# Input transfers on two queues, fewer products on zeros, and the output product moved behind the last down product

**Profiler page.** How to read it: one execution, slowest core, us unless ns; L and a number is a source line. 1 busy time by engine, 2 the same in 40 slices (tenths; PEclk the granted TensorE clock), 3 DMA queues, 4 the chain that set the end, 5 groups by cost and what they waited for, 6 DMA issues and landing times.

```text
span 82.3 us, 1766 instructions; the slowest of 8 cores (81.5 to 82.3 us)
## 1 busy us (share of the span) xinstructions
PE 76.9 (93%) x651; PEld 61.1 (74%) x651; DVE 50.2 (61%) x125; ACT 50.1 (61%) x105; POOL 42.8 (52%) x46
## 2 busy tenths in 40 slices
PE   3999999999999999998999999999999999999900
PEld 1333577888658998896897897698969798989700
DVE  0088632849988759749848749575856491462060
ACT  4100389955356979599499399679797592132110
POOL 3038379999509945961941603991489025070000
PEclk9999999999999999999999999999999999999999
DMA  1978999999999999999610000000000000000001
GB/s 15 296 153 258 340 288 324 307 344 350 329 322 335 304 350 343 342 297 333 251 56 0 0 0 0 0 8 0 0 0 0 8 0 0 8 0 0 0 0 64
DMA packets 4439, 12.40 MB, mean 151 GB/s; under 512 B 496, under 2 KB 976, under 8 KB 4432
## 3 DMA queue, kind: packets, MB, share of 16 engines
q1 hardware_dynamic: 4288, 12.16, 45.9%
q10 hardware_dynamic: 144, 0.15, 0.6%
HBM read 12.17 MB, written 0.13 MB: 149 GB/s over the span
## 4 chain that ended last, share of the span: by engine, by line
PE 87%; DVE 5%; ACT 2%; issue 2%; POOL 1%; POOLq 0%
PE ps L526 14%; PE ps L480 12%; PE ps L429 10%; PE ps L334 8%; PE ps L336 7%; PE ps L335 7%; PE ps L446 6%; PE ps L471 3%; PE ps L494 3%; PE ps L456 3%; PE ps L380 2%; PE ps L390 2%; PE ps L384 2%; PE ps L344 2%; DVE probs L731 2%
## 5 line engine op out<-in xcount | busy, mean ns | idle before, releaser
L876 POOL TENSOR_TENSOR up_lo<-up_w,up_hi 128x704 fp32r<-128x704 f32 x16 | 26.9, 1705 | 20.9 <-ACT up_hi L633 20.9
L718 DVE TENSOR_REDUCE negmax<-ps 128x1 f32<-128x1024 f32 (+3 forms) x12 | 12.0, 1041 | 3.0 <-PE ps L434 3.0
L526 PE MATMUL ps<-zeros 128*128 128x512 bf16 x38 | 11.7, 470 | 1.3 <-POOL zeros L828 1.3
L633 ACT ACTIVATE up_hi<-up_w 128x704 fp32r<-128x704 f32 x16 | 12.4, 796 | 0.0
L480 PE MATMUL ps<-down_w,hid_t 128*128 128x256 f32 (+1 forms) x50 | 12.3, 379 | 0.0
L334 PE MATMUL ps<-up_hi,xo_hi 128*128 128x352 f32 x32 | 11.0, 345 | 0.0
L336 PE MATMUL ps<-up_hi,xo_lo 128*128 128x352 f32 x32 | 10.3, 322 | 0.0
L335 PE MATMUL ps<-up_lo,xo_hi 128*128 128x352 f32 x32 | 10.3, 321 | 0.0
L526 PEld LDWEIGHTS ps<-zeros 128*128 128x128 bf16 x38 | 4.3, 118 | 7.3 <-issue 4.1
L480 PEld LDWEIGHTS ps<-down_w,hid_t 128*128 128x128 f32 (+1 forms) x50 | 8.9, 190 | 0.9
L613 ACT ACTIVATE th<-ps 128x352 f32<-128x352 f32 (+1 forms) x10 | 4.3, 433 | 4.9 <-PE ps L336 3.0
(11 more groups left out here) (123 smaller groups left out, 149.9 us busy)
## 6 DMA issues: line engine op xcount, KB each, us to landing
up_w<-w SPq DMA_DIRECT2D x8, 704.0 KB, 14.5
down_w<-w SPq DMA_DIRECT2D x6, 384.0 KB, 15.0
probs<-xk SPq DMA_DIRECT2D x3, 256.0 KB, 5.5
down_w<-w SPq DMA_DIRECT2D x3, 256.0 KB, 11.6
up_w<-w SPq DMA_DIRECT2D x2, 352.0 KB, 8.3
x<-xk SPq DMA_DIRECT2D x1, 256.0 KB, 3.3
wraw<-wk SPq DMA_DIRECT2D x1, 256.0 KB, 6.9
wraw<-wq SPq DMA_DIRECT2D x1, 256.0 KB, 7.0
```

The source lines that it names most:

```text
L526: nc.tensor.matmul(bank(B_UP + 1), zeros[:, 0:P], zeros[:, :], start=True, stop=True)
L633: nc.scalar.activation(up_hi[:, u % 2, e], up_w[:, u % SLOTS, e], ACT.Copy).then_inc(s_uphi, 1)
L718: nc.vector.tensor_reduce(negmax[:, c, n[0]:n[-1] + 1], scored(s, c), axis=X, op=ALU.max, negate=True).then_inc(s_max, 1)
L876: pool.tensor_tensor(out=up_lo[:, u % 2, e], in0=up_w[:, u % SLOTS, e], in1=up_hi[:, u % 2, e].bitcast(F32), op=ALU.subtract).then_inc(s_u ...
```

**Timings so far.**

- time, median of 3 (lowest to highest): 84.86 us (84.52 to 85.2)
- the profiled execution's own time: 84.55 us
- its span on the slowest core: 82.3 us (cores: 81.5 to 82.3)
- busy: VectorE, ScalarE, GpSimd: 50.2, 50.1, 42.8 us
- first product on zeros; last product of TensorE ends: 1.30 us; 78.4 us
- pair 0 of x issued, first used by VectorE: 0.72 us, 4.08 us
- tile 0 scaled (GpSimd); transposed (TensorE): 6.44 to 7.00 us; from 8.49 us
- statistics of tiles 4 to 7 begin: 7.17 us
- tile 1 scaled (ScalarE, after VectorE's `root 0`): 10.30 us
- queries begin; keys begin: 11.30 us; 15.73 us
- idle time of TensorE's products between them: none listed
- idle time that ended with VectorE's combination (L731): 0.2 us, once

**Task.**

```python
xn = _layernorm(x)
# attention
q = (x @ Wq).reshape(Bz, Tl, H, 2, D)
k = (x @ Wk).reshape(Bz, Tl, H, 2, D)
v = (x @ Wv).reshape(Bz, Tl, H, 2 * D)
o = o1 - lam * o2                      # each attend(): causal softmax(q k) v
o = o * jax.lax.rsqrt(jnp.mean(o * o, axis=-1, keepdims=True) + EPS) * g
s = (o * (1.0 - LAMBDA_INIT)).reshape(B, T, E) @ Wo
# experts
h = jax.nn.silu(jnp.einsum('td,edh->teh', xf, w1)) * jnp.einsum('td,edh->teh', xf, w3)
y = jnp.einsum('teh,ehd,te->td', h, w2, cw)
z = jax.nn.silu(xf @ sw1) * (xf @ sw3) @ sw2
x = x + s * _silu(y + z)
```

**Patch.** Pairs 1 and 3 of x and the key weights are issued by ScalarE's queue, with the small constants between them; pairs 0 and 2, the query weights and all the rest stay on SyncE's. Tiles 4 and 7 are scaled by VectorE. `WARM` falls from 3 to 2 products for each part behind the first (38 to 28 in all), and all but the last of these parts stand ahead of the queries. `output` stands last on TensorE's list, behind `down 8`. ScalarE's copy of the output product (`wo_copy`) is gone, and VectorE multiplies from the bank itself. ScalarE makes the high part of the key weights ahead of its tiles; VectorE takes `root 0` ahead of `stats 2`. The lists of all four engines have a new order between.

```diff
-WARM = [8] + 10 * [3]
+WARM = [8] + 10 * [2]
-NORM = {0: "pool", 1: "act", 2: "pool", 3: "act", 4: "act", 5: "pool", 6: "act", 7: "pool"}
+NORM = {0: "pool", 1: "act", 2: "pool", 3: "act", 4: "dve", 5: "pool", 6: "act", 7: "dve"}
 ORDER = {
     "pe": listed("""
-        zeros 0, zeros 1, zeros 2, zeros 3, zeros 4, x_transposed 0, zeros 5, zeros 6, zeros 7, zeros 8, queries, x_transposed 1,
-        x_transposed 2, up 0 0, x_transposed 3, x_transposed 4, x_transposed 5, x_transposed 6, x_transposed 7, logits, zeros 9, keys 0 0,
-        keys 0 1, keys 1 0, keys 1 1, zeros 10, up 0 1, scores 0, values_in 0, up 1 0, up 1 1, values_in 1, values_in 2, hidden_t 0, scores
-        1, transpose 0 0, up 2 0, up 2 1, values_in 3, down 0, hidden_t 1, scores 2, transpose 0 1, up 3 0, up 3 1, transpose 1 0, down 1,
...
-        variance, up 8 1, hidden_t 7, down 6, spread, hidden_t 8, down 7, output 0, output 1, down 8
+        zeros 0, zeros 1, zeros 2, zeros 3, zeros 4, zeros 5, x_transposed 0, zeros 6, zeros 7, zeros 8, zeros 9, queries, x_transposed 1,
+        x_transposed 2, up 0 0, x_transposed 3, x_transposed 4, x_transposed 5, x_transposed 6, x_transposed 7, logits, keys 0 0, keys 0 1,
+        keys 1 0, keys 1 1, zeros 10, up 0 1, scores 0, values_in 0, values_in 1, up 1 0, up 1 1, values_in 2, hidden_t 0, scores 1,
+        hidden_t 1, up 2 0, transpose 0 0, down 0, up 2 1, down 1, transpose 0 1, scores 2, transpose 1 0, up 3 0, values_in 3, up 3 1,
...
+        1, variance, hidden_t 7, down 6, hidden_t 8, down 7, spread, down 8, output 0, output 1
     """),
     "act": listed("""
-        lambda, own, normalise 1, normalise 3, normalise 4, normalise 6, queries, wk_parts, wv_parts, x_transposed 0, x_transposed 1,
+        lambda, own, wk_parts, normalise 1, normalise 3, normalise 6, queries, x_transposed 0, x_transposed 1, logits, keys 0 0, split_up 1
...
     "dve": listed("""
-        stats 0, lambda_dots, stats 1, stats 2, root 0, root 1, root 2, own, queries, x_transposed 0, x_transposed 1, keys 0 0,
+        stats 0, lambda_dots, stats 1, root 0, stats 2, own, root 1, root 2, normalise 4, normalise 7, lambda, queries, x_transposed 0,
...
     "pool": listed("""
-        root 0, normalise 0, root 1, normalise 2, root 2, own, normalise 5, normalise 7, wk_lo, set_apart 1, wv_lo, set_apart 3, bf_masks,
+        root 0, normalise 0, root 1, normalise 2, root 2, normalise 5, own, wk_lo, set_apart 3, set_apart 2, wv_lo, bf_masks, split_up 1 0,
...
         def _(sp):
             sp.dma_start(x01[:, :], xk[0]).then_inc(d_x[0], 16)
-            for n in range(1, NT // 2):
-                sp.dma_start(xn[:, 2 * n:2 * n + 2], xk[n]).then_inc(d_x[n], 16)
-            sp.dma_start(wraw[:, 1], wk).then_inc(d_wk, 16)
+            sp.dma_start(xn[:, 4:6], xk[2]).then_inc(d_x[2], 16)
             sp.dma_start(wraw[:, 0], wq).then_inc(d_wq, 16)
...
         def _(act):
+            act.dma_start(xn[:, 2:4], xk[1]).then_inc(d_x[1], 16)
             act.dma_start(small[:, :], small_in).then_inc(d_small, 16)
+            act.dma_start(xn[:, 6:8], xk[3]).then_inc(d_x[3], 16)
+            act.dma_start(wraw[:, 1], wk).then_inc(d_wk, 16)
...
-            def wo_copy():
-                act.wait_ge(s_so, 1)
-                nc.scalar.activation(so, bank(1, E), ACT.Copy).then_inc(s_soc, 1)
...
             link(nc.vector.scalar_tensor_tensor(gate, gate_th, 1.0, bank(B_ACC, E), ALU.add, ALU.mult))
-            dve.wait_ge(s_soc, 1)
-            link(nc.vector.tensor_tensor(gate, gate, so, ALU.mult))
+            dve.wait_ge(s_so, 1)
+            link(nc.vector.tensor_tensor(gate, gate, bank(1, E), ALU.mult))
             nc.vector.tensor_tensor(result, gate, raw(0), ALU.add).then_inc(s_res, 1)
```

More of the change, by code:

```diff
@@ L119 @@
-        transpose 1 1, scores 3, hidden_t 2, up 4 0, up 4 1, hidden_t 3, down 2, transpose 2 0, scores 4, transpose 2 1, up 5 0, up 5 1,
-        transpose 3 0, down 3, hidden_t 4, up 6 0, up 6 1, transpose 3 1, down 4, transpose 4 0, scores 5, transpose 4 1, up 7 0, up 7 1,
-        weighted_sum 0 0, hidden_t 5, weighted_sum 0 1, transpose 5 0, down 5, hidden_t 6, weighted_sum 1 0, weighted_sum 1 1, up 8 0,
-        variance, up 8 1, hidden_t 7, down 6, spread, hidden_t 8, down 7, output 0, output 1, down 8
+        zeros 0, zeros 1, zeros 2, zeros 3, zeros 4, zeros 5, x_transposed 0, zeros 6, zeros 7, zeros 8, zeros 9, queries, x_transposed 1,
@@ new lines @@
+        x_transposed 2, up 0 0, x_transposed 3, x_transposed 4, x_transposed 5, x_transposed 6, x_transposed 7, logits, keys 0 0, keys 0 1,
+        keys 1 0, keys 1 1, zeros 10, up 0 1, scores 0, values_in 0, values_in 1, up 1 0, up 1 1, values_in 2, hidden_t 0, scores 1,
+        hidden_t 1, up 2 0, transpose 0 0, down 0, up 2 1, down 1, transpose 0 1, scores 2, transpose 1 0, up 3 0, values_in 3, up 3 1,
+        transpose 1 1, scores 3, hidden_t 2, up 4 0, up 4 1, transpose 2 0, down 2, transpose 2 1, up 5 0, hidden_t 3, up 5 1, transpose 3
@@ L123 @@
+        0, scores 4, hidden_t 4, up 6 0, up 6 1, transpose 3 1, down 3, down 4, hidden_t 5, weighted_sum 0 0, scores 5, transpose 4 0,
+        weighted_sum 0 1, transpose 4 1, up 7 0, up 7 1, hidden_t 6, down 5, transpose 5 0, up 8 0, weighted_sum 1 0, weighted_sum 1 1, up 8
+        1, variance, hidden_t 7, down 6, hidden_t 8, down 7, spread, down 8, output 0, output 1
     """),
     "act": listed("""
-        lambda, own, normalise 1, normalise 3, normalise 4, normalise 6, queries, wk_parts, wv_parts, x_transposed 0, x_transposed 1,
@@ new lines @@
+        0, wv_parts, keys 0 1, keys 1 0, keys 1 1, split_up 1 1, tanh 0, split_up 2 0, split_up 2 1, exponentials 0 0, values_in 0,
+        exponentials 0 1, values_in 1, split_up 3 0, tanh 1, values_in 2, hidden_t 0, split_up 3 1, hidden_t 1, exponentials 1 0,
+        exponentials 1 1, tanh 2, transpose 0 0, split_up 4 0, transpose 0 1, split_up 4 1, transpose 1 0, exponentials 2 0, exponentials 2
+        1, values_in 3, tanh 3, transpose 1 1, split_up 5 0, split_up 5 1, hidden_t 2, exponentials 3 0, tanh 4, transpose 2 0, exponentials
@@ L134 @@
+        3 1, transpose 2 1, split_up 6 0, hidden_t 3, tanh 5, split_up 6 1, transpose 3 0, split_up 7 0, hidden_t 4, exponentials 4 0,
+        exponentials 4 1, transpose 3 1, tanh 6, hidden_t 5, split_up 7 1, split_up 8 0, transpose 4 0, exponentials 5 0, exponentials 5 1,
+        transpose 4 1, tanh 7, hidden_t 6, split_up 8 1, transpose 5 0, tanh 8 0, tanh 8 1, hidden_t 7, hidden_t 8
     """),
     "dve": listed("""
-        stats 0, lambda_dots, stats 1, stats 2, root 0, root 1, root 2, own, queries, x_transposed 0, x_transposed 1, keys 0 0,
@@ new lines @@
+        x_transposed 1, route_scores, route_groups, keys 0 0, keys 0 1, keys 1 0, keys 1 1, hidden 0, maxima 0 0, route_experts, maxima 0 1,
+        route_weights, combine 0, hidden 1, maxima 1 0, maxima 1 1, combine 1, hidden 2, maxima 2 0, maxima 2 1, combine 2, hidden 3, maxima
+        3 0, maxima 3 1, hidden 4, combine 3, hidden 5, maxima 4 0, maxima 4 1, combine 4, hidden 6, maxima 5 0, maxima 5 1, heads_out 0,
+        combine 5, l_eps, hidden 7, heads_out 1, squares, hidden 8 0, hidden 8 1, variance, factors, spread
@@ L141 @@
     """),
     "pool": listed("""
-        root 0, normalise 0, root 1, normalise 2, root 2, own, normalise 5, normalise 7, wk_lo, set_apart 1, wv_lo, set_apart 3, bf_masks,
-        split_up 1 0, set_apart 2, split_up 1 1, split_up 2 0, split_up 2 1, split_up 3 0, split_up 3 1, set_apart 0, split_up 4 0, split_up
-        4 1, split_up 5 0, split_up 5 1, split_up 6 0, split_up 6 1, split_up 7 0, split_up 7 1, split_up 8 0, split_up 8 1, heads_root
+        root 0, normalise 0, root 1, normalise 2, root 2, normalise 5, own, wk_lo, set_apart 3, set_apart 2, wv_lo, bf_masks, split_up 1 0,
@@ L146 @@
+        split_up 1 1, split_up 2 0, split_up 2 1, set_apart 0, set_apart 1, split_up 3 0, split_up 3 1, split_up 4 0, split_up 4 1, split_up
+        5 0, split_up 5 1, split_up 6 0, split_up 6 1, split_up 7 0, split_up 7 1, split_up 8 0, split_up 8 1, heads_root
     """),
@@ L215, in build @@
         fac = sb("fac", [P, 2, HEADS])
-        so, gate = wraw[:, 0, 0], wraw[:, 0, 1]
+        gate = wraw[:, 0, 1]
         gate_th, result = wraw[:, 1, 0], wraw[:, 1, 1]
@@ L255, in build @@
         s_placed = sem("own_placed")
-        s_pv, s_ot, s_sq, s_leps, s_vps, s_hvar, s_hroot, s_fac, s_fps, s_on, s_so, s_soc = map(
+        s_pv, s_ot, s_sq, s_leps, s_vps, s_hvar, s_hroot, s_fac, s_fps, s_on, s_so = map(
             sem, ["pv", "heads_copied", "squares", "l_eps", "variance", "variance_copied", "heads_root", "factors", "factors_spread",
-                  "o_normed", "wo_product", "wo_copied"])
+                  "o_normed", "wo_product"])
         s_gth, s_res = map(sem, ["gate_tanh", "result"])
@@ L466, in hidden_t @@
                 turn = copies_before(("hidden_t", u))
+                if u == 0:
+                    pe.wait_ge(s_klo, 1)
```

(5 more changed lines are left out.)

**Effect.** Run time went up by 2.5%.

| | before | after |
|---|---|---|
| median time | 84.78 us (84.52 to 85.2) | 86.88 us (86.82 to 86.97) |
| ratio, 95% interval | | 1.0247 (1.0193 to 1.03) |
| span of the slowest core (all cores) | 82.3 (81.5 to 82.3) us | 84.8 (81.8 to 84.8) us |
| keys begin; first scores begin | 15.73; 23.31 us | 18.57; 25.86 us |
| TensorE's last product ends | 78.39 us | 81.61 us |

The kernel became 2.5% slower where 2.5% faster was forecast. The cores drifted apart: one ended before the slowest core of the kernel before, three ended over 2.3 us behind it. The view of all cores, after: span and mean granted clock of TensorE.

A forecast was written before the change was run, and what follows sets the result against it. The prediction took TensorE to bound the kernel nearly throughout, busy for 76.9 of 82.3 us. Its terms, 1.6 (start) + 0.85 (end) - 0.4 (softmax loop), gave about 2.1 us gained: 82.7 us, range 81.5 to 84.2.

The forecast's parts named there:

- I count on 1.5 to 1.8 of the 2.2 us: Start, ahead of the first scores: taking ten products on zeros, 0.22 us each, off TensorE gains 1.5 to 1.8 us.
- strongest risk: Start and softmax loop: tile 0 or key weights land late, ScalarE's queue stands, TensorE idles 2 us or more; about 85.8 us.
- 0.8 to 0.9 us gained: End: work behind TensorE's last product falls from tanh and three VectorE operations, 1.8 us, to two, 0.9 us.
- I take 0.4 us off: Loop of scores, maxima, exponentials and combination: pulled ahead with hardly any slack, it makes TensorE wait, a loss of 0.4 us.

**Why the prediction was wrong.**

**The main cause.** ScalarE was made to split the key weights ahead of scaling tile 1, and the same change put their transfer fourth on ScalarE's own queue, where they land near 12.6 us instead of 9.5. ScalarE takes its list in order, so tile 1 stood behind a transfer that it doesn't need. TensorE idled 2.2 us ahead of the transpose of tile 1, and on five of the eight cores of the profiled execution its clock then fell from 2.4 to 1.2 GHz, for some 3 us. With that one instruction put back behind tile 1, and nothing else, the changed kernel ran at 0.988 of the kernel before instead of 1.025: 3.7%, about 3.1 us. With ten products on zeros in the gap instead, the weights still late, the clock stayed and it ran at 1.004: about 1.8 us of the 3.1 is the clock. The other 1.3 us are the wait, with some of the filler's own time in them.

**"I count on 1.5 to 1.8 of the 2.2 us" in the start: this step failed.** The change takes ten products on zeros away, worth 2.2 us if the work behind them is ready. The forecast saw both halves of the trap, the new queue and the new place of the split, and named them as its strongest risk; but it took the key weights as landing early enough, without a row for it. The wait is 2.2 us, and the products on zeros were not only filler: fewer of them brought the queries forward (10.48 us instead of 11.30), in front of data that came later. Even with all transfers back on their old queues and all new orders kept, first scores began 0.76 us earlier and not 1.6: TensorE then waited 0.9 us for the query weights. Where an engine shows no idle time because it is filled with dead work, the waits beneath can't be read from it; they are read from when the data arrive.

**How late the transfers came.** The key weights were issued 0.45 us earlier than before, at 2.11 us, and landed 3 us later. ScalarE's queue had 0.93 MB to deliver, the key weights last, and SyncE's went on beside it, also with transfers that used to follow the key weights: it had moved 1.84 MB by 12.6 us. Between 1 and 10 us the two queues moved nearly as many packets, 508 and 555, and ScalarE's got 0.82 of 1.94 MB, 42%. The Trainium skill (DMA: Bandwidth & Descriptors, Queues, rings and completion order) states that each transfer engine takes the queues in turn, a packet at a time; the near-equal counts agree with it. The small constants, now behind a pair of x, were first used at 8.45 us instead of 5.23, and pair 0 at 5.03 instead of 4.08, and TensorE waited up to 1.5 us for one or the other ahead of tile 0. The changed kernel with all transfers on their old queues and the split still ahead ran at 0.977 of the kernel before, the one with the new queues and the split put back at 0.988: the late transfers cost about 0.9 us more even where the split is out of their way.

**The clock was missing from the sum.** The forecast counted what TensorE would idle, and nothing for slower products behind it. The granted clock of the slowest core is 0.85 over 12 to 16 us and 0.72 over 16 to 20 us, and there `up 0 0` and ten transposes cost 1.85 + 2.10 us instead of 1.19 + 1.09. Not every core falls. Two cores began their queries at 10.25 us and idled 2.4 us ahead of tile 1; one kept 1.00, had its keys begin at 16.82 us and ended at 82.9, the other fell, had its keys begin at 18.46 and ended at 84.7: 1.8 us apart, as much as the filler gave back. A third kept 1.00 behind 2.3 us and ended at 81.8 us, earlier than the slowest of the kernel before; it had also begun tile 0 at 7.26 us, 1.2 us ahead of the slowest. As the metric is the slowest of eight, one core that falls is enough, and in each of the four executions at least two had a mean of 0.98. The Trainium skill (TensorE: Matmul & The Clock Gate, What's actually happening) states that the clock has just these two levels and drops back after idleness; the trace agrees, as ten transposes behind the gap took 2.10 us instead of 1.09.

**"0.8 to 0.9 us gained" at the end: right.** Output product last, no copy of it: 0.97 us instead of 1.77 us behind TensorE's last product. Made alone in the kernel before, it gave a ratio of 0.991, 0.76 us, with an interval of 0.35 to 1.2 us.

**"I take 0.4 us off" for the softmax loop: right in kind, somewhat too small.** From first scores to last product it took 81.61 - 25.86 = 55.75 us instead of 55.08, 0.7 us more; the wait for VectorE's combination grew from 0.2 to 0.8 us, also with the transfers on their old queues.

**Without the trap the forecast would have held.** With the transfers on their old queues, orders, products on zeros and end all new, the kernel runs at 0.977 of before, where 82.7 / 84.86 = 0.975 was predicted. That is partly luck. The start gave half of what was counted, and the three steps of this kernel's trace add up to only 0.76 + 0.80 - 0.67 = 0.9 us, as its slowest core's span shows, 81.5 us against 82.3. The rest of the ratio comes from the kernel before, whose slowest core ended at 82.4 to 83.5 us in the 18 executions timed beside it; no run shows why.

**Not shown:** the kernel before with these transfers and the early split was meant to rebuild the loss. It was 8.4% slower, but on the slowest core of its trace mainly through VectorE's small operations behind 20 us; its wait for tile 1 was only 0.9 us, since twelve products on zeros, not eight, stood ahead of the queries. That the loss needs both the late transfer and the split in front of tile 1 is shown in the changed kernel, where taking away either one removed it. That it also needs queries that come early fits these numbers, but no run changed the number of products on zeros alone.

**What to carry to other kernels.**

On an engine that works in order, an instruction that waits for a transfer belongs behind everything that others wait for and that doesn't need it; move a transfer to a fuller or slower queue only together with its first reader. Two queues share the transfer engines, so a transfer that is issued earlier, on a second queue, can land later (here 3 us), when the first queue's next transfers no longer wait behind it. Take filler products away only after reading when the data behind them lands, and put the fall of the clock, not just the gap, into the price of letting TensorE idle.

**What the runs showed of the hardware.**

- The clock fell behind an idle stretch of 2.2 us on some cores and not behind one of 2.3 us on another, in the same execution; ten filler products of 2.3 us in all kept it at 1.00 there on every core.
- Operations of GpSimd that follow each other without a gap can hold up a small operation of VectorE for microseconds. With the transfers on two queues and the early split in the kernel before, a `TENSOR_SCALAR` of 128x16 took 3.30 us on the slowest core and 0.16 us on another: it began at 20.15 us, among four operations of GpSimd that follow each other from 20.11 us, and ended at 23.45, just as the last of them did (22.82 + 0.61 = 23.43). A `TENSOR_TENSOR` of 128x16 from 27.91 us took 1.64 us and ended within a chain of three GpSimd operations of about 1.66 us each, at the end of the second (26.14 + 2 x 1.66 = 29.5). A `MAX8` at 29.58 us kept to 0.19 us beside the third, and on the other core a `RECIPROCAL` kept to 0.25 us, at 20.29 us, beside an operation of GpSimd from 20.21 to 21.92. The Trainium skill (SBUF — State Buffer, SBUF: two separate sides) states that the two engines share a pair of ports which one operation holds for its whole length, and that only some forms of VectorE's operations need it; the trace agrees. The two cores that ended at 88.4 and 89.8 us had such operations of 3.75 and 3.30 us; TensorE waited 1.9 and 2.3 us on the one and 1.4 and 2.8 us on the other for what VectorE makes behind them, and its clock fell as well (granted clock 0.88 over 26 to 40 us on both).
